# A written-out attention order, a redone FFN and scan prologue, and the index spread on ScalarE

## What was changed

- The spreads from chunk 3 on leave GpSimd: ScalarE does each as a Copy with a scale, ahead of the fourth leaf of the chunk before.
- Attention's loop is replaced by an order for both batches, written out per engine; TensorE puts the K product of batch 1 behind the read-out of batch 0, and so on.
- The plan's parts move: 9 at the end of the first phase, 56 at the end of attention's routing and 68 at the end of the FFN as before; the scan prologue has 6 parts where it had 10. The parts of the scan steps, of the "last" place and of the gates stay as they are, so all counts behind the prologue are lower by 4.
- In the FFN three of the parts stand between the two bias adds, and ScalarE makes no leaves beyond those needed there.
- ScalarE's tables are loaded by hand: exp at the start, gelu at the start of the FFN, a set with both exp and ln after the gelus, and exp again when the tanh work begins in the second batch.
- The scan prologue is worked in halves, TensorE's dt product no longer waits for VectorE's B and C parts, the first scan input is made on VectorE straight from PSUM, and the dummy matmuls there become 6 for 10.

```diff
-    counts += [("sums", SUMS_PARTS[0]), ("start of attention", SUMS_PARTS[1]), ("attention", FIRST_PARTS)]
-    for i in range(NB):
-        counts += [(("attention", i, j - 1), n) for j, n in enumerate(A_PARTS[i])]
+    counts += [("sums", SUMS_PARTS)] + [(("attention", j), n) for j, n in enumerate(A_PARTS)]
...
-SUMS_PARTS = (6, 0)
-FIRST_PARTS = 9
-A_PARTS = ((5, 2, 0, 1, 12), (3, 2, 0, 2, 7))
-ROUTER_PARTS = (4, 0)
-F_PARTS = [3, 9]
-SCAN_PARTS = (5, 1, 4, 0)
+SUMS_PARTS = 6
+A_PARTS = (13, 3, 1, 3, 1, 5, 2, 2, 5, 9)
+ROUTER_PARTS = (0, 3)
+F_PARTS = [3, 3, 6]
+SCAN_PARTS = (2, 0, 4, 0)
...
-WARM = (0, 10, 2, 0, 6, 10)
+WARM = (0, 10, 2, 0, 6, 6)
...
+    def scalar_spread(self, eng, c):
+        word = self.word[:, c % WORDS, 0:LCH[c][1]]
+        eng.wait_ge(self.index_in[c % WORDS], (c // WORDS + 1) * 16)
+        eng.wait_ge(self.spread_r, c)
+        eng.activation(word, word, ACT.Copy, scale=SPREAD).then_inc(self.spread_r, 1)
...
-    def pool_spreads(self, eng, place):
-
-
-        while self.pool_spreads_made < min((PARTS_BY[place] + 2) // 9 + WORDS, len(LCH)):
-            if self.pool_spreads_made == VECTOR_SPREADS:
-                eng.wait_ge(self.spread_r, VECTOR_SPREADS)
-            self.spread(eng, self.pool_spreads_made)
-            self.pool_spreads_made += 1
-
     def more_leaves(self, eng, n):
         for _ in range(n):
-            self.one_leaf(eng, self.leaves_made // 8, LEAF_ORDER[self.leaves_made % 8])
+            c, at = divmod(self.leaves_made, 8)
+            self.one_leaf(eng, c, LEAF_ORDER[at])
             self.leaves_made += 1
-
-    def scalar_leaves(self, eng, place):
+            if at + 1 == SPREAD_AT and VECTOR_SPREADS <= c + 1 < len(LCH):
+                self.scalar_spread(eng, c + 1)
+    def few_leaves(self, eng, place, coming, most):
+        self.more_leaves(eng, max(0, min(self.leaves_by(place, True), self.leaves_made + most) - self.leaves_made,
+                                  self.leaves_by(coming, False) - self.leaves_made))
+    def leaves_by(self, place, ahead):
         c, part = divmod(PARTS_BY[place], 9)
         ready = 0
-        while ready < 8 and LEAF_FREE.get(LEAF_ORDER[ready], 0) <= part:
+        while ahead and ready < 8 and LEAF_FREE.get(LEAF_ORDER[ready], 0) <= part:
             ready += 1
-        while self.leaves_made < min(8 * (c + 1) + ready, 8 * len(LCH)):
-            self.one_leaf(eng, self.leaves_made // 8, LEAF_ORDER[self.leaves_made % 8])
-            self.leaves_made += 1
+        return min(8 * (c + 1) + ready, 8 * len(LCH))
+    def scalar_leaves(self, eng, place, ahead=True):
+        self.more_leaves(eng, max(0, self.leaves_by(place, ahead) - self.leaves_made))
...
+            q_exponents(0)
+            lu.more_leaves(eng, 4)
+            k_exponents(0)
+            lu.scalar_leaves(eng, ("attention", 1))
+            transposed_x(1)
+            lu.scalar_leaves(eng, ("attention", 3))
+            transposed_at(0)
+            k_exponents(1)
+            lu.more_leaves(eng, 4)
+            q_exponents(1)
+            for j in range(4, 8):
+                lu.scalar_leaves(eng, ("attention", j))
+            exponents(0)
+            gathered(0)
+            lu.scalar_leaves(eng, ("attention", 8))
+            transposed_at(1)
+            spreading(0)
+            lu.scalar_leaves(eng, ("attention", 9))
+            exponents(1)
+            gathered(1)
...
+            k_input(0)
+            q_features(0)
+            stats_h(1)
+            k_features(0)
+            normalise(1)
+            values(0)
+            lu.vector_parts(eng, ("attention", 1))
+            masked(0)
+            lu.vector_parts(eng, ("attention", 2))
+            heads_out(0)
+            out_bias(0)
+            lu.vector_parts(eng, ("attention", 3))
+            k_input(1)
+            lu.vector_parts(eng, ("attention", 4))
+            k_features(1)
+            lu.vector_parts(eng, ("attention", 5))
+            q_features(1)
+            lu.vector_parts(eng, ("attention", 6))
+            residual(0)
+            stats_h1(0)
+            lu.vector_parts(eng, ("attention", 7))
+            router_input(0)
+            logits(0)
+            values(1)
+            ranks(0)
+            masked(1)
+            taken(0)
+            lu.vector_parts(eng, ("attention", 8))
+            heads_out(1)
+            weights(0)
+            out_bias(1)
+            lu.vector_parts(eng, ("attention", 9))
+            residual(1)
+            stats_h1(1)
+            router_input(1)
...
+            k_product(0)
+            v_product(0)
+            kv_product(0)
+            eng.wait_ge(xn_r, 2)
+            features(xn, t_x)
+            read_out(0)
+            k_product(1)
+            eng.wait_ge(a_r, 1)
+            features(at, t_a)
+            q_product(1)
+            o_product(0)
+            v_product(1)
+            eng.wait_ge(k_sum, 2)
+            rows(0)
+            kv_product(1)
+            read_out(1)
+            gather(0)
+            eng.wait_ge(a_r, 2)
+            features(at, t_a)
+            spread(0)
+            o_product(1)
...
+            eng.preload_act_table_set("gelu_and_others")
...
-            lu.scalar_leaves(eng, ("ffn", 1))
+            eng.preload_act_table_set("natural_log_exp_and_others")
+            lu.scalar_leaves(eng, ("ffn", len(F_PARTS) - 1), ahead=False)
...
-            lu.vector_parts(eng, ("ffn", 1))
+                lu.vector_parts(eng, ("ffn", j + 1))
...
-            for n in range(AHEAD):
+            for n in range(1, AHEAD):
...
-                eng.wait_ge(xb_r, b + 1)
-                eng.activation(flat(dt[:, p]), flat(du[:, p]), ACT.Abs).then_inc(sp_s, 1)
-                eng.wait_ge(sp_s, 2 * b + 1)
+                for half in range(2):
+                    eng.wait_ge(xb_r, 2 * b + half + 1)
+                    eng.activation(half_of(dt, p, half), half_of(du, p, half), ACT.Abs).then_inc(sp_s, 1)
+                eng.wait_ge(sp_s, 3 * b + 2)
                 eng.activation(flat(dt[:, p]), flat(dt[:, p]), ACT.Exp, scale=-1.0).then_inc(sp_s, 1)
-                eng.wait_ge(sp_s, 2 * b + 2)
-                eng.activation(flat(dt[:, p]), flat(dt[:, p]), ACT.Ln, bias=1.0).then_inc(sp_r, 1)
+                eng.wait_ge(sp_s, 3 * b + 3)
+                for half in range(2):
+                    eng.activation(half_of(dt, p, half), half_of(dt, p, half), ACT.Ln, bias=1.0).then_inc(sp_r, 1)
...
+                    if back and n == GATE:
+                        eng.preload_act_table_set("exp_and_others")
...
-
+                    coming = ("states", i, n + 1) if n + 1 < SS else ("states", i + 1, 0) if front else ("states", i, n)
+                    lu.few_leaves(eng, ("states", i, n), coming, 1)
+            lu.more_leaves(eng, 4)
             eng.wait_ge(c_in, 6 * 16)
             eng.activation(A[:, :, :], al[:, :, :], ACT.Exp).then_inc(c_a, 1)
             transposed_z(0)
-            lu.scalar_leaves(eng, ("scan", 0))
+            lu.more_leaves(eng, 1)
             rank_input(0)
-            lu.scalar_leaves(eng, ("scan", 1))
+            lu.more_leaves(eng, 2)
...
-                eng.wait_ge(p_sc, b + 1)
-                eng.tensor_tensor(h[:, b], two(MB), h[:, b], ALU.add).then_inc(h2_r, 1)
+                for t in range(T):
+                    eng.wait_ge(p_sc, b * T + t + 1)
+                    eng.tensor_tensor(h[:, b, t], PS[:, MB + t, :], h[:, b, t], ALU.add).then_inc(h2_r, 1)
+                    eng.wait_ge(h2_r, b * T + t + 1)
+                    eng.bn_stats(stz[:, t, :], h[:, b, t, :]).then_inc(stz_s, 1)
...
             def make_du(b, p):
-                eng.wait_ge(dt_s, b + 1)
-                eng.tensor_tensor(flat(du[:, p]), flat(dt[:, p]), flat(zT[:, :, :]), ALU.mult).then_inc(du_r, 1)
-                eng.wait_ge(du_r, b + 1)
+                eng.wait_ge(dt_s, 2 * (b + 1))
+                eng.tensor_tensor(du[:, p, :, 0:1], dt[:, p, :, 0:1], zT[:, :, 0:1], ALU.mult).then_inc(du_s, 1)
+                eng.wait_ge(du_s, b + 1)
                 eng.memset(dt[:, p, :, 0:1], 1e30).then_inc(dt_r, 1)
+                eng.tensor_tensor(du[:, p, :, 1:SEQ], dt[:, p, :, 1:SEQ], zT[:, :, 1:SEQ], ALU.mult).then_inc(du_r, 1)
+            def first_input():
+                eng.wait_ge(p_b, 1)
+                eng.wait_ge(du_r, 1)
+                eng.tensor_tensor(bu[:, 0], du[:, 0], PS[:, BB, 0:SEQ].unsqueeze(1).broadcast_to([P, KB, SEQ]),
+                                  ALU.mult).then_inc(first_r, 1)
...
-            lu.vector_parts(eng, ("scan", 0))
             eng.wait_ge(c_in, 6 * 16)
             for k in range(KB):
                 ins = eng.tensor_scalar(diag[:, k, :], ident[:, :], Dc[:, k:k + 1], None, ALU.mult)
             ins.then_inc(c_a, 1)
             eng.wait_ge(c_a, 2)
             eng.tensor_scalar(A[:, :, :], A[:, :, :], -1.0, None, ALU.mult).then_inc(c_a, 1)
+            lu.vector_parts(eng, ("scan", 0))
             parts(0, 0)
```

(76 more changed lines are left out.)

94 lines of the change are left out of this document (37 added, 57 removed).

## The program it belongs to

```python
h = s4d_kernel(x)                                         # 64 complex states, 512 outputs per channel
h = h + linear_attention(layernorm(h), wq, wk, wv, wo)    # elu + 1 features, 16 heads
h = h + routed_ffn(layernorm(h), Wr, W1, W2)              # top 32 of 256 tokens, exact gelu
h = h + selective_scan(layernorm(h), W_dt, W_B, W_C, D)   # 16 states a channel, softplus
def _ghost_linear(x, idx, lut):                           # lut has 16 entries
    w = lut[idx]
    return jnp.einsum('bsh,oh->bso', x, w)
gate = _ghost_linear(x, gate_idx, lut)                    # 512 -> 1376
up = _ghost_linear(x, up_idx, lut)
h = h + _ghost_linear(jax.nn.silu(gate) * up, down_idx, lut)
```

## The kernel as it stood

| | |
|---|---|
| time, median of 3 runs | 511.88 us (511.02 to 513.39) |
| profiled execution | 512.88 us, span 511.2 us on the slowest core |
| busy, share of the span | PE 73%, weight load 52%, DVE 83%, ACT 58%, POOL 38% |
| leaves (L184, ACT) | 119 of full width or nearly, 138.7 us, 1198 ns each |
| merges (L197, DVE) | 86.5 us in 68 and 64.0 us in 51, 1257 to 1314 ns each |
| spreads (L170, POOL) | 14, 48.2 us, 3447 ns each |
| scans (L1559, DVE) | 64, 74.6 us, 1207 ns each |

### Its profile

How to read it: one execution, slowest core, us unless ns; L and a number is a source line. 1 busy time by engine, 2 the same in 40 slices (tenths; PEclk the granted TensorE clock), 3 DMA queues, 4 the chain that set the end, 5 groups by cost and what they waited for, 6 DMA issues and landing times.

```text
span 511.2 us, 5540 instructions; the slowest of 8 cores (504.7 to 511.2 us)
## 1 busy us (share of the span) xinstructions
PE 375.2 (73%) x1888; PEld 263.7 (52%) x1888; DVE 424.2 (83%) x588; ACT 295.2 (58%) x392; POOL 196.7 (38%) x151
## 2 busy tenths in 40 slices
PE   0026697696897897969775647456888679998997
PEld 0025697554743844324444335346677568886443
DVE  4999996886879796476759997899999977999982
ACT  1139859993576172582686354843556514998830
POOL 4699900606012503030166733364334520254200
PEclk9998888698899797797695767557899959999999
DMA  6810001584011029112001000000000100112002
GB/s 151 205 62 1 1 1 43 166 253 158 1 41 41 1 97 273 52 42 46 13 0 42 1 0 1 1 0 0 1 1 2 41 0 1 42 42 62 2 0 82
DMA packets 8476, 25.18 MB, mean 49 GB/s; under 512 B 2688, under 2 KB 3328, under 8 KB 6912
## 3 DMA queue, kind: packets, MB, share of 16 engines
q1 hardware_dynamic: 8448, 24.82, 16.8%
HBM read 23.77 MB, written 1.05 MB: 49 GB/s over the span
## 4 chain that ended last, share of the span: by engine, by line
PE 27%; DVE 15%; issue 8%; ACT 4%; POOL 0%; DVEq 0%; ACTq 0%
PE PS L1764 14%; PE PS L1776 7%; DVE sc_states L1559 7%; PE PS L1744 2%; DVE sc_states L1567 2%; PE PS L1675 1%; DVE lu_leaf L197 1%; ACT lu_leaf L184 1%; ACT PS L1439 1%; DVE lu_w L197 1%; ACT sc_bs L1427 1%; PE PS L1702 1%; PE PS L1694 1%; PE PS L1712 1%; DVE sc_stz L614 1%
## 5 line engine op out<-in xcount | busy, mean ns | idle before, releaser
L184 ACT ACTIVATE lu_leaf<-lu_word,lu_lut,lu_step 128x1024 f32<-128x1024 uint8 (+2 forms) x119 | 138.7, 1198 | 31.8 <-DVE lu_leaf L197 17.1
L1369 POOL TENSOR_TENSOR sc_states<-sc_du,sc_bs 128x1024 f32<-128x1024 f32 x32 | 75.2, 2369 | 82.3 <-ACT sc_bs L1427 56.1
L197 DVE COPY_PREDICATED lu_leaf<-lu_word,lu_leaf 128x1024 f32<-128x1024 uint8 (+2 forms) x68 | 86.5, 1314 | 0.6 <-ACT lu_leaf L184 0.5
L1559 DVE TENSOR_TENSOR_SCAN sc_states<-PS,sc_states 128x512 f32<-128x512 f32 x64 | 74.6, 1207 | 7.7 <-ACT PS L1439 7.5
L1439 ACT ACTIVATE PS<-sc_dt,sc_A 128x256 f32<-128x256 f32 x128 | 54.7, 467 | 39.0 <-DVE sc_states L1559 38.7
L170 POOL TENSOR_SCALAR lu_word<-lu_word 128x1024 int32<-128x1024 int32 (+2 forms) x14 | 48.2, 3447 | 63.5 <-DMA lu_word<-in_idx 63.5
L578 PE MATMUL PS<-s_QB,lu_w 128*32 128x64 f32 x512 | 35.0, 241 | 45.6 <-ACT s_QB L411 35.4
L197 DVE COPY_PREDICATED lu_w<-lu_word,lu_leaf 128x1024 f32<-128x1024 uint8 (+2 forms) x51 | 64.0, 1257 | 1.4
L1744 PE MATMUL PS<-ident,sc_states 128*128 128x128 f32 x256 | 47.1, 345 | 19.3 <-DVE sc_states L1567 19.3
L578 PEld LDWEIGHTS PS<-s_QB,lu_w 128*32 128x32 f32 x512 | 34.5, 126 | 45.9 <-POOL lu_w L305 45.9
L1744 PEld LDWEIGHTS PS<-ident,sc_states 128*128 128x128 f32 x256 | 40.2, 181 | 24.5 <-DVE sc_states L1567 23.3
(11 more groups left out here) (230 smaller groups left out, 594.0 us busy)
## 6 DMA issues: line engine op xcount, KB each, us to landing
lu_word<-in_idx SPq DMA_DIRECT2D x15, 512.0 KB, 3.7
home<-in_W SPq DMA_DIRECT2D x6, 1024.0 KB, 10.2
home<-in_w_attn SPq DMA_DIRECT2D x4, 1024.0 KB, 12.4
w<-in_W SPq DMA_DIRECT2D x2, 1024.0 KB, 14.6
out_h<-h SPq DMA_DIRECT2D x4, 256.0 KB, 2.1
ff_b<-in_b SPq DMA_DIRECT2D x2, 256.0 KB, 3.9
lu_word<-in_idx SPq DMA_DIRECT2D x1, 384.0 KB, 3.2
s_xc<-in_xc SPq DMA_DIRECT2D x1, 256.0 KB, 4.5
```

The costliest lines, as they stand in the source:

```text
L184: eng.activation(out, self.bit(c, 0), ACT.Identity, bias=self.lut[:, 2 * j:2 * j + 1], scale=self.step16[:, j:j + 1]).then_inc(self.leaf_r, 1)
L197: eng.copy_predicated(part(to), self.bit(c, bit + 1), part(src)).then_inc(self.merged, 1)
L1369: eng.tensor_tensor(bu[:, n % RING], du[:, p], bs[:, n % RING, :].unsqueeze(1).broadcast_to([P, KB, SEQ]), ALU.mult).then_inc(bu_s, 1)
L1559: eng.tensor_tensor_scan(x, a[:, half, :], x, 0.0, ALU.mult, ALU.add).then_inc(scan_s, 1)
```

## Measured

New time over old: 0.9733, so faster.

The changed kernel takes 498.53 us (median of 5; lowest 498.12) against 511.46 us (median of 5) for the kernel before. The ratio is 0.9733, 95% interval 0.9708 to 0.9757: 2.7% faster, some 13 us. The forecast was 501 us, range 494 to 507.

A forecast was written before the change was run, and what follows sets the result against it. The prediction took attention as bound by a chain across TensorE, VectorE and ScalarE, and the scan steps by VectorE. Gains of 4 + 3.5 + 7 + 1 less losses of 2.4 and 2 gave 11 us, so 501 us, range 494 to 507.

The forecast's parts named there:

- The prologue's term: Scan prologue, scatter to first scan, 33.6 us: fewer parts, loads and leaves ahead and a first input on VectorE save about 7 us.
- The table loads: Scan prologue: a load of 1.28 us gone at the dt product and another before the decays, within the 7 us.
- Attention, 4 us forecast: Attention: batch 1 work in TensorE's waits of 4.70 and 3.24 us, and roots not queued behind spreads, return about half.
- The FFN, 3.5 us forecast: FFN: merges in VectorE's 3.39 us gap and fewer leaves before the first scatter, where TensorE idles 4.68 us, give 3.5 us.
- Second softplus, 1 us forecast: Second batch's softplus: the same two table loads gone return 1 us.
- The tail (the gates' stretch), +4.4 us forecast: Tail: two losses, 2.4 us at the gate product of chunk 9 and 2 us for ScalarE filled by spreads.
- a stall at the gate product of chunk 9: Gates: chunk 9's product needs three merges behind the last norm, about 3.7 us, 1.3 hidden; 2.4 us lost.
- The ScalarE term: Tail: ScalarE, busy 32.25 of 35 us, is filled by a spread per chunk of about 1.1 us; 2 us charged.
- The strongest case against the forecast: Attention and tail: ScalarE becomes the limit, 1 us for each of 14 chunks, prologue's gain eaten: 515 us; chance of slower 0.04.

## Afterwards

### Why the total was right and its parts were not

The forecast of 501 us was a sum of six terms; the measured 498.5 us is near it because misses of opposite sign met. **The main cause of the gain is the scan prologue, which shrank from 32.2 to 21.1 us on the median core.** With the FFN's 2.6 us and the second batch's steps' 2.9 us this makes 16.6 us, of which the stretch of the gate products in the tail gives back 5.5. Of the 12.9 us measured, 11.6 are in the medians of the stages; the rest is attention on the slowest core. (A lookup "part" is one of the nine pieces of VectorE's work on a chunk of the last layer's weights, mostly a merge.)

- **The prologue's term, 7 us forecast, was 11.1 us.** The mechanisms were right and the term was too small. Undone one at a time in the changed kernel they cost: four lookup parts (with one leaf) back in the prologue, +3.8 us; three leaves and two table loads back around the softplus, +3.3 us; the FFN's old order, +2.4 us in the prologue alone. They need not add, and what is left, about 1.6 us, falls to the halves, the dt product that no longer waits for B and C, the first scan input made on VectorE, and two leaves fewer ahead of the rank input; none of these was tried alone. What the forecast lacked was the clock. Before, TensorE idled 4.7 us ahead of the scatter, had a granted clock of 0.50 there (the 1.2 GHz level) and took 3.75 us for it; now it idles 1.1 us, is granted 1.00 (2.4 GHz) and takes 1.96 us. With the FFN's old order put back it idled 5.4 us, was granted 0.50 and took 3.75 us again. The forecast counted the idle time, but not the slower products behind it. The Trainium skill's "TensorE: Matmul & The Clock Gate" (Part 1) says that an idle stretch puts the array back to 1.2 GHz and busy time restores 2.4; the trace agrees, with 0.50 against 1.00 at the same four matmuls.
- **The table loads** were forecast at 1.28 us each, and that is what rows of this kernel show (1.28 us, with the activation starting as it ends). The Trainium skill's "ScalarE: Activation LUTs" (Table sets) says that one set holds both ln and exp, which is what lets a single hand-made load stand in for the switches around the softplus. The trace agrees: it has four loads where the kernel before had seven, and none between the softplus and the decays.
- **Attention, 4 us forecast, gave 0.1 us on the median core (107.8 to 107.7), 1 us on the mean and 2.1 us on the longest (111.0 to 108.9).** This step failed. It read two waits of TensorE (4.70 us before the K-V product, 3.24 us before the routing rows) as time of which half would come back. The written-out order did win at first: the wait before the K-V product fell to 1.47 us and the first batch's routing rows started at 159.4 us instead of 165.2. But behind the second read-out VectorE has four merges ahead of the head outputs and ScalarE leaves ahead of their transpose; on the slowest core TensorE waited 2.71 us there, was granted a clock of 0.51, and took 9.59 us for the output product that had taken 7.13. On seven of the 8 cores that product took 8.8 to 9.6 us. With attention's old order put back and all else as changed it took 7.1 to 7.7 us on all 8, and attention 105.7 us instead of 107.7. Over the five runs with the written-out order attention's mean is 107.4 us, for 105.6 with the old one. So the new order cost about 2 us, and moving the spreads off GpSimd gave about as much with the old order (107.8 to 105.7); with the new order the spreads back on GpSimd made it 108.5, 0.8 us more. The cores' ranges overlap, so these sizes are rough; why some cores keep the full clock in that product was not settled.
- **The FFN, 3.5 us forecast, gave 2.6 us.** The merges did fill the gap before the second bias add (3.39 us idle, then 0.68). Putting the old order back cost 4.2 us, so the term was of the right kind and size.
- **Second softplus, 1 us forecast.** Its loads fall in the first batch's steps, which became 0.4 us shorter. VectorE's waits of 0.7 and 1.0 us behind the loads are gone, and so is one of 2.4 us for the second batch's projections; but its busy time in these steps rose from 74.1 to 77.2 us (one core of each), with five merges falling there for three. So work that moved there took most of what the waits gave back.
- **The tail (the gates' stretch), +4.4 us forecast, was +5.5 us, and half of its reasoning fell, so that the sum came near by luck.** The forecast had 2.4 us for a stall at the gate product of chunk 9 and 2 us for ScalarE filled by spreads. The stall is real and was larger: 4.44 us of waiting for the third merge, and then a granted clock of 0.72 over the 6 us of the product itself, which took 5.28 us for the 3.6 of full rate. With the four parts put back the stretch fell from 57.5 to 52.4 us, which is nearly all of it. The ScalarE term was next to nothing: with the spreads put back on GpSimd the stretch was 57.2 us.
- **Not in the forecast at all: 2.9 us less in the second batch's steps.** The forecast said that the steps stay bound by VectorE, and gave them no term. Here VectorE has four merges for five, and its waits there, 1.05, 0.45 and twice 0.20 us before, shrank to one of 0.24 us (one core of each). With the four parts put back the second batch's steps were as long as before (76.8 us against 75.7) and the first batch's longer than ever (81.2 against 79.3 before and 78.9 changed): four leaves then stood on ScalarE ahead of a copy that TensorE needed, and VectorE waited 4.73 us behind that, and 2.46 us behind a gate product in the second batch. With the spreads back on GpSimd the second batch's steps took 74.4 us. So which parts fall on which step, and what leaves they draw, matters as much as their number.

The strongest case against the forecast, that ScalarE would become the limit, did not come: ScalarE has 303.2 us of work for 295.2, and the spreads' move gained 3 us at most (500.5 and 501.5 us with it undone, on a chip where the kernel before took 513.6 and 512.6 us for 511.5).

### What to carry to other kernels

A wait on the fullest engine is only worth its length if the next link of the chain is ready: before counting it as gain, look at what stands behind it in each in-order stream, above all optional work that is put "as far ahead as the buffers allow". Background work ahead of a serial stretch can cost that stretch nearly all of its time, and moved behind it, it can come due where the next engine stalls. It also shifts all that follows: leaving four parts out of the prologue saved 3.8 us there and 6.3 us in the scan steps, and cost 5.1 us in the tail. And an idle gap of TensorE is to be priced with the slower products behind it.

### What was not expected of the hardware

- A spread (128x1024 integers times a constant) takes 3.4 us on the mean of 14 on GpSimd (2.8 us the median, as recorded) and 1.04 to 1.05 us as a scaled copy on ScalarE. Moving the 14 took 48 of the 53 us off GpSimd and added 14.0 us to ScalarE, of which 3.8 us came back from three table loads less.
- Loading a table set that is already loaded costs the full 1.28 us, as the run with three leaves and two loads put back shows (238.66 to 239.94 and 244.51 to 245.79); nothing skips it.
